# Down's low part by seven block products over pairs of output chunks, with the weights streamed in pieces and their block sums made in batch 0

### Which function is being tuned?

```
y    = x @ W.T + 2 * lora(x, ids)          # top-2 gates of 8 experts
gate = y @ W_gate.T
up   = y @ W_up.T
h    = silu(gate) * up                     # 512 x 3584 per batch
out  = x + h @ W_down.T                    # 512 x 1024 per batch
```

### What was edited?

Down's product with h's low part is done as Gate/Up's already is: over pairs of output chunks (four in a batch), with halves of the contraction (MH = 14 chunks of h) and halves of the tokens as blocks. Seven products of 14 matmuls of 256 columns take the place of 56 matmuls of 512 columns in a pair. The product with the high part stays as it is (56 matmuls of 512 columns in a pair).

- Wd is streamed in nine pieces a pair (448 KB each; four raw, five block sums) through seven slots. The block sums of Wd, of halved weights, are made once in batch 0's Gate/Up, units 1 to 14: SP loads Wd (`load_wd`), ACT halves it in 16 instructions of 1792 elements, DVE makes 20 sums of 1792 elements into two buffers, SP stores them to a scratch tensor `down_dram`.
- To make room, the load and split of the next batch's x and W move within batch 0's Gate/Up: x from unit 4 to unit 15 (its split from units 8 to 15 to units 17 to 24), W from units 10, 12, 14 to 6, 8, 10 (its split from 18, 21, 24 to 9, 11, 13).
- h's block sums are made by DVE in `h_sums` after the last of base's main products (in batch 3 right after Gate/Up): five sums and two halvings of 3584 elements.
- ACT copies two products of each pair (`copy_down`), DVE combines the rest; three 256-column buffers d1, d32, d45.
- `settle` of the next batch moves behind pair 0 of Down on ACT and DVE; on SP the loads of Gate/Up's first weights move into pair 1, and the loads for units 2 and 3 of the next batch ahead of the last two stores.

```diff
+    PIECES = (("raw", 0, 0), ("sum", 1), ("sum", 0), ("raw", 1, 1), ("raw", 1, 0), ("raw", 0, 1),
+              ("sum", 2), ("sum", 3), ("sum", 4))
...
+    FINAL_C1, FINAL_C0, FINAL_A, FINAL_B, FINAL_5, FINAL_7, FINAL_6 = 2, 3, 5, 6, 7, 8, 9
...
+    DOWN_SUMS = {3 * q + 3 + j: [(q, c) for c in cs]
+                 for q in range(PAIRS) for j, cs in enumerate(((0, 1), (2, 3), (4,)))}
...
+            def load_piece(b, j):
+                if j >= PIECE_SLOTS:
+                    sp.wait_ge(s_piece, pieces_done(b, 0, j - PIECE_SLOTS + 1))
                 elif b + 1 < NB:
+                    sp.wait_ge(s_main, OC * (b + 1) + (6 if j < 2 else OC))
...
                     if b == 0:
                         store_mixed(s)
+                        for q, c in DOWN_SUMS.get(s, ()):
+                            store_down_sum(5 * q + c)
+                            if c == 4 and q + 2 < PAIRS:
+                                load_wd(q + 2)
...
+                    q, i = divmod(j - PIECE_SLOTS, NP)
+                    if q >= 1 and i == 0:
+                        store(OC * b + 2 * q - 2)
+                        store(OC * b + 2 * q - 1)
...
+                    if q == 1 and i == 1 and b + 1 < NB:
+                        for s in range(1, GU_SLOTS):
+                            load_gu(b + 1, s)
+                        sp.wait_ge(s_y, OC * (b + 2))
...
+                        for n in range(MC * (b + 1), MC * (b + 1) + 2):
+                            load_mix_a(n)
+                            load_mix_c(n)
                 if b + 1 < NB:
                     load_mix_a(MC * (b + 1) + 2)
                     load_mix_a(MC * (b + 1) + 3)
                     load_mix_c(MC * (b + 1) + 2)
+                store(OC * b + OC - 2)
+                store(OC * b + OC - 1)
...
+            def down_low(bank, second, w, y, start):
+                at = slice(HALF, T) if second else slice(0, HALF)
+                for k in range(MH):
+                    mm = MM(bank[:, at], w[:, k, :], y[:, k, :], start=(start and k == 0), stop=False,
+                            skip_group_check=True)
+                return mm
...
+                        down_high(even_hi, w, 0, True).then_inc(s_piece, 1)
+                    down_low(even, False, piece(b, j + 1), h11, True).then_inc(s_piece, 1)
+                    pe.wait_ge(s_hsum, 5 * b + 1)
+                    down_low(odd, False, piece(b, j + 2), h_sum[:, 0], True).then_inc(s_piece, 1)
...
+                    down_high(odd_hi, piece(b, j + 3), 1, True).then_inc(s_piece, 1)
+                    w = piece(b, j + 4)
+                    down_high(odd_hi, w, 0, False)
...
+                    pe.wait_ge(s_dcopy, 2 * i + 2)
+                    pe.wait_ge(s_hsum, 5 * b + 3)
+                    down_low(odd, True, w, h12, False).then_inc(s_piece, 1)
+                    w = piece(b, j + 5)
+                    down_high(even_hi, w, 1, False)
+                    pe.wait_ge(s_hsum, 5 * b + 5)
+                    down_low(even, False, w, h21, False).then_inc(s_piece, 1)
...
+                    pe.wait_ge(s_d32, i + 1)
+                    down_low(odd, True, piece(b, j + 6), h22, False).then_inc(s_piece, 1)
+                    down_low(odd, False, piece(b, j + 7), h_sum[:, 2], False).then_inc(s_piece, 1)
+                    pe.wait_ge(s_d34, i + 1)
+                    down_low(even, True, piece(b, j + 8), h_sum[:, 1], False).then_inc(s_piece, 1)
...
+                    if b and o == OC - 1:
+                        h_sums(b - 1)
                     chunk_max(b, o)
...
+            def down_weight_sum(q, c):
+                n = 5 * q + c
+                dve.wait_ge(s_dhalf, 4 * q + (2, 3, 4, 4, 4)[c])
+                if n >= 2:
+                    dve.wait_ge(d_dsum[n % 2], 16 * (n // 2))
...
+                V.tensor_tensor(wd_sum[n % 2][:], left, right, op).then_inc(s_dsum, 1)
...
+                V.tensor_tensor(h_sum[:, 0], h11, h22, ALU.add).then_inc(s_hsum, 1)
+                V.tensor_tensor(h_sum[:, 1], h11, h12, ALU.add).then_inc(s_hsum, 1)
...
+                step(V.tensor_tensor(h12, h12, h22, ALU.subtract))
+                V.tensor_scalar(h12, h12, 0.5, None, ALU.mult).then_inc(s_hsum, 1)
+                V.tensor_tensor(h_sum[:, 2], h21, h22, ALU.add).then_inc(s_hsum, 1)
...
+                step(V.tensor_tensor(h21, h21, h11, ALU.subtract))
+                V.tensor_scalar(h21, h21, 0.5, None, ALU.mult).then_inc(s_hsum, 1)
...
+                    dve.wait_ge(s_piece, pieces_done(b, q, FINAL_A))
+                    dve.wait_ge(s_dcopy, 2 * i + 2)
+                    V.tensor_tensor(d32[:], odd[:, HALF:T], d32[:], ALU.add).then_inc(s_d32, 1)
...
+                    if q == 0 and b + 1 < NB:
+                        settle(b + 1)
...
+            def copy_down(b, q):
...
+                act.wait_ge(s_piece, pieces_done(b, q, FINAL_C1))
+                if i:
+                    act.wait_ge(s_o, OC * b + 2 * q)
+                S.mul(d32[:], even[:, 0:HALF], -1.0).then_inc(s_dcopy, 1)
+                act.wait_ge(s_piece, pieces_done(b, q, FINAL_C0))
+                S.copy(d1[:], odd[:, 0:HALF]).then_inc(s_dcopy, 1)
```

More of the change, by code:

```diff
@@ L31 @@
 GU_SLOTS = 4
-DOWN_SLOTS = 2
+PIECE_SLOTS = 7
 W_SLOTS = 3
@@ L107, in adaln_ffn @@
         x_lo = sb("x_lo", 102, [P, KC, T], F32R)
-        down1 = sb("down1", 86, [P, MC, P], F16)
-        xr = sb("xr", 93, [P, XR, T], F32)
-        o_sb = sb("o_sb", 97, [P, OUT, T], F32)
+        wd_half = sb("wd_half", 86, [P, 2, 2, MC, P], F16)
+        wd_sum = (sb("wd_sum0", 114, [P, MH, P], F16), sb("wd_sum1", 200, [P, MH, P], F16))
+        pieces = [sb(f"piece{i}", 135 + 3.5 * i if i < 2 else 86 + 3.5 * (i - 2), [P, MH, P], F16)
+                  for i in range(PIECE_SLOTS)]
+        xr = sb("xr", 103.5, [P, XR, T], F32)
+        o_sb = sb("o_sb", 107.5, [P, OUT, T], F32)
+        h_sum = sb("h_sum", 113.5, [P, 3, MH, HALF], F16)
+        d1 = sb("d1", 200, [P, HALF], F32)
+        d32 = sb("d32", 201, [P, HALF], F32)
+        d45 = sb("d45", 202, [P, HALF], F32)
         w_hi = sb("w_hi", 118, [P, W_SLOTS, 2, KC, P], F32R)
@@ L160, in adaln_ffn @@
         d_gu = [sem(f"d_gu{i}") for i in range(GU_SLOTS)]
-        d_down = [sem(f"d_down{i}") for i in range(DOWN_SLOTS)]
+        d_piece = [sem(f"d_piece{i}") for i in range(PIECE_SLOTS)]
+        d_wd = [sem(f"d_wd{i}") for i in range(2)]
+        d_dsum = [sem(f"d_dsum{i}") for i in range(2)]
         d_mixed = [sem(f"d_mixed{i}") for i in range(2)]
@@ L545, in gateup @@
                         products_576(n + 1)
-            def down(b):
[L548 to L575, removed]
@@ new lines, in piece, with down_high @@
+            def piece(b, j):
+                pe.wait_ge(d_piece[j % PIECE_SLOTS], 16 * piece_loads(b, j))
+                return pieces[j % PIECE_SLOTS]
+            def down_high(bank, w, half, start):
+                for k in range(MH):
+                    mm = MM(bank, w[:, k, :], h[:, half * MH + k, 0, :], start=(start and k == 0), stop=False,
+                            skip_group_check=True)
+                return mm
+            def down_low(bank, second, w, y, start):
+                at = slice(HALF, T) if second else slice(0, HALF)
+                for k in range(MH):
+                    mm = MM(bank[:, at], w[:, k, :], y[:, k, :], start=(start and k == 0), stop=False,
+                            skip_group_check=True)
+                return mm
@@ new lines, in down @@
+            def down(b):
+                h11, h12 = (h[:, 0:MH, 1, j * HALF:(j + 1) * HALF] for j in range(2))
+                h21, h22 = (h[:, MH:MC, 1, j * HALF:(j + 1) * HALF] for j in range(2))
+                for q in range(PAIRS):
+                    n = MC * (b + 1)
+                    ahead = q == PAIRS - 1 and b + 1 < NB
+                    i, j = PAIRS * b + q, NP * q
+                    (even, odd), (even_hi, odd_hi) = down_banks(q)
+                    if q >= 2:
+                        pe.wait_ge(s_o, OC * b + 2 * q - 2)
+                    elif b + 1 == NB:
+                        pe.wait_ge(s_sg, MC * NB - (2 if q == 0 else 0))
+                        pe.wait_ge(s_hf, MC * NB - (2 if q == 0 else 0))
+                    elif q == 1:
+                        pe.wait_ge(s_yc, OC * (b + 2))
+                    w = piece(b, j)
+                    if q == 0:
+                        for k in range(MH):
+                            pe.wait_ge(s_hhi, MC * b + k + 1)
+                            mm = MM(even_hi, w[:, k, :], h[:, k, 0, :], start=(k == 0), stop=False,
+                                    skip_group_check=True)
+                        mm.then_inc(s_piece, 1)
+                        pe.wait_ge(s_hlo, MC * b + MH)
+                    else:
+                        down_high(even_hi, w, 0, True).then_inc(s_piece, 1)
+                    down_low(even, False, piece(b, j + 1), h11, True).then_inc(s_piece, 1)
+                    pe.wait_ge(s_hsum, 5 * b + 1)
```

(32 more changed lines are left out.)

212 lines of the change are left out of this document (135 added, 77 removed).

### Where does the old version spend its time?

How to read it: one execution, slowest core, us unless ns; L and a number is a source line. 1 busy time by engine, 2 the same in 40 slices (tenths; PEclk the granted TensorE clock), 3 DMA queues, 4 the chain that set the end, 5 groups by cost and what they waited for, 6 DMA issues and landing times.

```text
span 1370.7 us, 18979 instructions
## 1 busy us (share of the span) xinstructions
PE 1361.7 (99%) x7534; PEld 819.8 (60%) x7534; DVE 611.5 (45%) x1171; ACT 349.2 (25%) x579; POOL 172.9 (13%) x159
## 2 busy tenths in 40 slices
PE   9999999999999999999999999999999999999999
PEld 7854444575446666678444666667744566666444
DVE  5477676787114455541411454553141145545211
ACT  4353434253002233322100233332210122232000
POOL 3200201030000122112000113221200011111000
PEclk9999999999999999999999999999999999999999
DMA  7146554334425776502641667641254256655231
GB/s 256 37 150 242 195 192 170 119 97 157 155 92 156 245 223 185 166 30 86 210 138 55 216 216 229 179 145 36 94 186 142 85 181 184 184 179 184 85 123 62
DMA packets 81448, 207.85 MB, mean 152 GB/s; under 512 B 9296, under 2 KB 9296, under 8 KB 80848
## 3 DMA queue, kind: packets, MB, share of 16 engines
q1 hardware_dynamic: 80784, 206.08, 46.4%
q10 hardware_dynamic: 576, 0.56, 0.1%
HBM read 179.87 MB, written 26.74 MB: 151 GB/s over the span
## 4 chain that ended last, share of the span: by engine, by line
PE 97%; DMA 1%; DVE 1%; POOL 0%; SPq 0%; issue 0%; ACT 0%
PE banks L563 28%; PE banks L532 21%; PE banks L496 18%; PE banks L489 7%; PE banks L488 7%; PE banks L408 4%; PE banks L410 4%; PE banks L409 4%; PE banks L361 1%; DMA mix_a<-mix_dram 1%; DMA w_raw<-W 1%; PE banks L436 1%; PE banks L437 1%; PE banks L435 1%; PE banks L364 1%; PE banks L478 0%
## 5 line engine op out<-in xcount | busy, mean ns | idle before, releaser
L563 PE MATMUL banks<-h,down 128*128 128x512 f16 x1792 | 388.4, 379 | 0.0
L532 PE MATMUL banks<-y_hi,gu_ring 128*128 128x512 f16 x1344 | 316.5, 379 | 0.0
L563 PEld LDWEIGHTS banks<-h,down 128*128 128x128 f16 x1792 | 175.1, 98 | 210.2 <-issue 0.8
L532 PEld LDWEIGHTS banks<-y_hi,gu_ring 128*128 128x128 f16 x1344 | 131.5, 98 | 124.0
L488 PE MATMUL banks<-y_hi,gu_ring 128*128 128x512 f16 x432 | 163.7, 379 | 0.0
L489 PE MATMUL banks<-y_lo,gu_ring 128*128 128x512 f16 x432 | 163.7, 379 | 0.0
L1018 ACT ACTIVATE sg<-banks,sc 128x512 f32<-128x512 f32 x112 | 76.9, 687 | 298.1 <-DVE banks L842 136.2
L1143 POOL TENSOR_TENSOR m<-m,m 128x256 f32<-128x256 f32 x84 | 60.8, 724 | 612.4 <-DVE m L823 612.4
L1054 ACT COPY m<-banks 128x256 f32<-128x256 f32 x84 | 31.0, 369 | 370.0 <-PE banks L496 370.0
L1125 POOL TENSOR_TENSOR w_lo<-w_raw,w_hi 128x1024 fp32r<-128x1024 f32 x31 | 75.3, 2436 | 228.1 <-ACT w_hi L942 228.1
L845 DVE TENSOR_TENSOR banks<-banks,m 128x256 f32<-128x256 f32 x84 | 36.3, 433 | 146.6 <-PE banks L532 146.6
(11 more groups left out here) (123 smaller groups left out, 1458.9 us busy)
## 6 DMA issues: line engine op xcount, KB each, us to landing
mix_c<-mix_dram SPq DMA_DIRECT2D x84, 384.0 KB, 4.0
gu_ring<-Wg SPq DMA_DIRECT2D x112, 256.0 KB, 2.9
gu_ring<-Wu SPq DMA_DIRECT2D x112, 256.0 KB, 2.9
down<-Wd SPq DMA_DIRECT2D x32, 896.0 KB, 5.0
mix_a<-mix_dram SPq DMA_DIRECT2D x84, 256.0 KB, 2.7
mix_dram<-mixed SPq DMA_DIRECT2D x28, 640.0 KB, 4.1
w_raw<-W SPq DMA_DIRECT2D x32, 512.0 KB, 3.6
x_raw<-xT SPq DMA_DIRECT2D x4, 2048.0 KB, 9.1
```

The source lines that it names most:

```text
L532: mm = MM(bank, w[:, k, :], y_hi[:, k, :], start=False, stop=(k == KC - 1), skip_group_check=True)
L563: mm = MM(bank, down_ring[slot][:, m, :], h[:, m, part, :], start=(m == 0), stop=(m == MC - 1))
```

### How fast was the old version?

| | |
|---|---|
| median of 3 runs | 1374.35 us (1372.89 to 1375.62) |
| the profiled execution, its own time | 1372.57 us |
| span of its trace, first to last instruction | 1370.7 us |
| TensorE (PE) busy | 1361.7 us, 99% of the span |
| VectorE (DVE), ScalarE (ACT), GpSimd (POOL) busy | 611.5, 349.2, 172.9 us |
| mean DMA rate | 152 GB/s |

### What did the forecast say?

PE was taken as the bound, 97% of the span. From 1372.6: -22.5 (Down) - 2.8 (stall) + 0.4 (h's sums) + 0.2 (Down's end) = 1347.9, plus 1.8 to the median: 1349.7, so 1350 us; range 1346 to 1360.

### What happened to the run time?

Change in run time: -1.8%.

| | before | after |
|---|---|---|
| median | 1374.98 us (1372.89 to 1376.42, 4 runs) | 1349.97 us (1349.06 to 1350.42, 4 runs) |
| the profiled execution | 1372.57 | 1350.42 |
| span of its trace | 1370.7 | 1348.1 |

The ratio of the runs is 0.9818 with a 95% interval of 0.9801 to 0.9835: 25 us, 1.8% faster. Medians and ratios are of runs in the fast state alone; one run of the kernel before, beside the experiment with a shorter gap, took 5085 us at a granted clock of 0.28 and is not counted.

The account below looks back on a forecast made before the run.

Parts of the forecast that it names:

- PE's saving: Down: four pairs take 91.1 us against 96.71, 5.6 us less a batch, 22.5 us in four.
- The stall that goes: Starts of Gate/Up 1 to 3: PE's wait for mix_a goes, gain 2.8 us in all; bounds 0 and 2.8.
- Batch 0 costs nothing: Batch 0's Gate/Up: the added DVE, ACT and DMA work hides behind PE; 0 us, bounds 0 and 10.
- The DMA ceiling of 326 GB/s: Batch 0, units 0 to 14: engines full at 326 GB/s, 339 needed, so transfers may end 4 us late.
- it fits, barely: Batch 0: between two sums sharing a buffer DVE has 4.9 us of work; a store lands in 4.1 us.
- the cover: Batch 0: weights asked for and results held three units ahead, so roughly 14 us of lag costs nothing.
- h's sums: Start of Down: PE waits for DVE's first sum of h, 0.2 us each in batches 0 and 3.
- settle behind pair 0: Down, pair 1: d32 follows settle on DVE with 3 us margin; costs nothing, bound 3 us a batch.
- the first: Rival: batch 0 does not hide all its new work, 2 to 10 us exposed, 1352 to 1360; chance 0.10.
- the third: Rival: the sums' stores pace batch 0; at a 14 us landing 34 us are exposed, 1384; chance 0.03.
- the second: Rival: Down waits for DVE (settle, h's sums) or a late piece, 1 to 3 us in up to three batches; chance 0.10.
- The fourth: Rival: a 256-column matmul costs more than half of a 512-column one, 129.6 ns, about 1382 us; chance 0.02.

Follow-up runs that it names:

- the experiment with a shorter gap: The changed kernel with the loads of mix_a and mix_c for units 2 and 3 between Down's last two stores on SP: 1358.51 us, ratio 0.9891.
- the doubled stores: The changed kernel with each of the 20 sums of Wd stored twice, once to a tensor nobody reads: 1363.02 us, ratio 0.9926 to the kernel before.
- the single buffer: The changed kernel with one buffer for the sums of Wd in place of two: 1384.84 us, ratio 1.0077 to the kernel before.

### Why was the prediction right?

The median came out at 1350.0 and 1350 was forecast, closer than the terms deserve. From one profiled execution to the other it was -22.1 us where the sum had -24.7: 1.5 us of the difference is the late first load, 0.6 lies in Down, and 0.5 is time outside the span. The 1.8 us that the prediction added to come from that execution to the median happened to cover most of it, although the execution after is the slowest of its four. So the hit to 0.3 us (1349.7 in the sum) is luck; that the gain is PE's, in Down and at the stall, is not. Step by step:

- **PE's saving**: forecast 22.5 us. The price of 109 ns and the pair of 22.77 us held (109.1 and 22.78). Batches 1 and 2 gained 5.6 us each, as forecast; with batches 0 and 3, which also wait for h's sums, Down gained 21.5 in all where 22.1 were forecast.
- **The stall that goes**: 2.8 us. The gaps of 1.1, 0.75 and 1.0 us are gone, and the order alone removes them.
- **Batch 0 costs nothing**: right, by the same 244.2 us and by the run without the work. Two of its terms were off, on opposite sides. The DMA ceiling of 326 GB/s was too low: the kernel after moved 352 to 380 GB/s where it was full, and in the kernel before the stretch just ahead of the one that the prediction took had more, at the same share:

```profile
107.00:112.00 5.00, 5.00 (x24) 2.25 (x23) 2.57 (x7) 4.29 (x3) 0.00 (x0) 1.00 0.99 358
```

And "it fits, barely" was too kind to the sums' stores: their median landing was 4.0 us, as assumed, but 5.1 up to 177 us, with four of 10 to 12 us where DMA was full, and DVE waited for three of them, 5.0 us at the longest and 9.7 in all. So x went out at 191.74 and landed in 7.9 us, 22 us after unit 14 and not 14; ACT waited 4.5 us for it and PE not at all. Of the cover, an estimate of 14 us, DVE's lag used 8.3; one more store for each sum broke through it.

- **h's sums**: 0.2 us in each of two batches was forecast, and they are where PE waited. By the starts of its products it was 0.36 and 0.37 us.
- **settle behind pair 0**: the forecast margin was 3 us. In the timeline of DVE after, batch 1,

```profile
672.88 0.15 DVE L803 TENSOR_REDUCE y_max<-y_part 128x1 f32<-128x8 f32 x1
...
686.77 0.42 DVE L1024 TENSOR_TENSOR d<-banks,d 128x256 f32<-128x256 f32 x1
```

settle begins at 672.88 and d32 is there at 687.2. PE needs it for the second half of 28 block products that start at 688.52, so at 690.05: 2.9 us.

The rivals: the first (batch 0 does not hide its work) and the third (the sums' stores pace it) are real mechanisms, and the doubled stores and the single buffer made them decide; at the size that the change has they don't. Of the second only the waits on h's sums came, 0.7 us in all; settle at its old place costs more, but by another wait, that on ACT's copies. The fourth is out by the price of 256 columns. Their prices lacked a term. A stall was priced at its idle time, but it can cost the clock as well: 1.7 us on top of a gap of 2.9.

### What carries over to other kernels?

Where PE is the chain, price a change in matmuls from runs of them in the chain of waits, by columns; a scheme that trades columns for additions then pays as far as the additions lie beside PE. Before such work goes into a stage, add up that stage's DMA bytes and its engines' free time, not the kernel's average: here the DMA engines were full for 42 us of batch 0's Gate/Up (share 0.97 to 1.01) at a mean of 194 GB/s over the kernel, and 9 MB more there cost half the gain. Order on the queues decided as much as arithmetic: one call of settle at another place took back 31 us, three loads ahead of a store gave 3 of the 25.

### What did the runs show of the hardware?

A short idle time of PE can cost more than itself. The gaps between PE's products from Gate/Up 0 on, in all runs, by the products' starts: none of the ten gaps of 0.7 to 1.6 us brought the granted clock down from 2.4 GHz (three of them in the kernel before). Of the seven of 2.0 to 2.8 us two did, one of 2.1 and one of 2.8, while 2.4, 2.5 and 2.7 us did not. All ten of 2.9 to 10.3 us did: the clock was at 1.2 GHz in them or right behind them, and the products there took nearly twice their time (in the kernel with doubled stores, 0.43 us in place of 0.216). What decides at gaps of 2 to 3 us is open.
